# A two-layer binary residual block: upper additions on VectorE in PSUM, and lower additions behind the larger sign

## The chip, the cores and the metric

The kernel runs on 8 cores of one Trainium2 chip. Each core has a TensorE (matrix products into PSUM), a VectorE, a ScalarE and a GpSimd for elementwise work, and a SyncE (SP) that issues the transfers. In this kernel VectorE and ScalarE read PSUM, and GpSimd works on SBUF alone. The engines run side by side and are ordered by semaphores only. Every core does the same program on the same images, with its own 32 of the 256 output channels in the second layer. The metric is the device time of the slowest core in microseconds (us).

## The reference

The block has two 3x3 convolutions with binary inputs and binary weights, each followed by a batch norm over all 32 images, the addition of its input and a maxout:

```python
a1 = binary_activation(x, alpha_a1, beta_a1)                      # alpha * (sign(x - beta) + beta)
out = batchnorm(conv3x3(a1, binarize_weight(w1)), g1, b1)
out = maxout(out + x, pos1, neg1)                                 # pos * relu(v) - neg * relu(-v)
x1 = out
a2 = binary_activation(out, alpha_a2, beta_a2)
out = batchnorm(conv3x3(a2, binarize_weight(w2)), g2, b2)
out = maxout(out + x1, pos2, neg2)
```

x is (32, 256, 28, 28) in f32. The batch norm of the first layer needs the statistics of all images, so the kernel has three phases.

## The kernel before

The channels are two halves of 128 partitions, o = 0 (lower) and o = 1 (upper), 784 pixels each. The first phase convolves all 32 images and keeps the results as int16 in `conv`. The last phase, after the second batch norm, makes the output. The change is in the second phase, a loop over images m, written out by hand for each engine. An engine executes its own instructions in the order in which they are written; who waits for whom is said by semaphores.

For one image m, the second phase does this:

- TensorE, `finish_spread(m, o)` (L466 in `spread`), puts the part of the convolution that depends on position and bias into PSUM, `prod[:, o]`. Where the image's upper half isn't added elsewhere, `finish_input(m)` (L515, four f32 matmuls) first adds x of the upper half to it through an identity. Each half has one buffer in PSUM, so it waits for the normalization of the image before.
- VectorE, `normalize(m, o)` (L945): late = conv * scale + prod, from SBUF and PSUM into SBUF.
- GpSimd, `add_input(m)`: late += x for the lower half (L1159). In one image of four (`upper_by_pool(m)`, m = 1, 5, ..., 29) it also adds the upper half (L1163), and TensorE leaves that image's L515 out.
- ScalarE, `signs2(m)`: two signs of each half, with the positive and the negative slope (L706 into `q`, L708 into `other_sign`, which has two buffers).
- VectorE, `larger_sign(m)` (L951): the larger of both is the binary activation; three images later in the loop.
- SP moves the core's own channels of `late` to `x1` (L366), and loads x three images ahead (`load_half`, L332), each half when its buffer is free.

The second convolution takes images in groups of four (`QUAD`). Group g begins at m = 6 + 4g (`START`), and the group's work is spread over four steps, (m - 6) % 4:

- step 0: TensorE sums the channels of four images (`channel_sums`, L452), VectorE does own branch (L957) and own maxout (L961) of the own channels;
- step 1: VectorE copies the sums (L972); TensorE adds the box sums of the group before (`spread2`, L554);
- steps 1 to 3: GpSimd makes 3x3 box sums out of the copy: hor (L1147) and sums (L1148) behind the image's addition of step 2, box (L1151) behind that of step 3;
- step 2: VectorE copies the finished result z of the group before (L966); step 3: it takes its statistics (L989);
- all steps: TensorE's products of the second convolution (`products2`, L543), 144 matmuls a group.

The statements of VectorE's loop in their order: larger sign of m - 3, normalize (m, 0), own branch, copies, normalize (m, 1), own maxout, statistics.

## Time and profile before

| | us |
|---|---|
| median of 3 runs | 452.75 (452.35 to 453.96) |
| profiled execution | 453.17 |
| its span on the slowest core | 451.4 |
| spans of the eight cores | 447.5 to 451.4 |
| VectorE busy | 405.3 (90%) |
| TensorE matmuls busy | 380.7 (84%) |
| ScalarE busy | 341.3 (76%) |
| GpSimd busy | 164.7 (36%) |

The span runs from the first to the last instruction of the core. "Busy" counts the time in which an instruction of the engine is under way, also the time in which an instruction that has started is held up. The second phase begins near 270 us and its last normalization is at 410. In rows of instructions, the first number is the start in us from the beginning of the span and the second the time in us from the start of the first to the end of the last instruction of the row; two instructions of one engine overlap by some hundredths.

### The profile page before, as it was taken

The page shows a single profiled execution, that of the slowest core. Times are in us where ns is not written, and L with a number is a line of the kernel's source. Part 1 is how long each engine was busy: PE and PEld are TensorE (multiplying, and loading weights), DVE is VectorE, ACT ScalarE, POOL GpSimd, SP SyncE. Part 2 cuts the span into 40 slices and gives each one's busy share as a digit, 9 for nine tenths or more (in the row PEclk, how much of TensorE's full clock was granted, in tenths as well). Part 3 has the DMA queues.
Part 4 walks back from the last instruction along what each step waited for, and adds up shares of the span by engine and source line. Part 5 has one row for each costly group of instructions (what it writes and reads, how often), then busy time and mean ns, then how long its engine had stood idle before and what let it go on. Part 6 is the DMA issues. An engine that isn't in the chain of part 4 may idle for free.

```text
span 451.4 us, 8393 instructions; the slowest of 8 cores (447.5 to 451.4 us)
## 1 busy us (share of the span) xinstructions
PE 380.7 (84%) x3281; PEld 189.4 (42%) x3281; DVE 405.3 (90%) x622; ACT 341.3 (76%) x430; POOL 164.7 (36%) x145
## 2 busy tenths in 40 slices
PE   0299799999999999999999547799879989797962
PEld 0154354555555555555545212244434434343531
DVE  4679999989899898998989976899999999999586
ACT  1988778878788788887856538887979779796055
POOL 7003015240030401204021008558768577595022
PEclk9999899999999999999999855699998999997987
DMA  7976332332423423321060007786665766740006
GB/s 203 339 226 219 110 106 86 130 111 104 144 96 120 144 81 134 134 84 70 13 203 0 0 1 203 222 233 186 204 197 166 239 176 192 209 124 19 3 36 249
DMA packets 18279, 62.22 MB, mean 138 GB/s; under 512 B 2624, under 2 KB 3008, under 8 KB 18112
## 3 DMA queue, kind: packets, MB, share of 16 engines
q1 hardware_dynamic: 17664, 61.45, 43.2%
q8 instruction: 26, 0.43, 0.4%
q10 hardware_dynamic: 576, 0.24, 0.2%
q14 instruction: 13, 0.11, 0.1%
HBM read 55.26 MB, written 3.21 MB: 130 GB/s over the span
## 4 chain that ended last, share of the span: by engine, by line
PE 51%; DVE 24%; POOL 10%; issue 8%; ACT 3%; DMA 3%; SPq 1%; DVEq 0%; POOLq 0%; ACTq 0%
PE prod L500 37%; DVE late L945 6%; DVE q L951 3%; PE term L466 3%; PE prod L515 3%; DMA xs<-x 3%; DVE conv L961 3%; POOL late L1159 2%; PE prod L543 2%; POOL late L1163 2%; POOL hor L1147 2%; DVE late L900 1%; DVE late L915 1%; PE prod L452 1%; POOL box L1151 1%
## 5 line engine op out<-in xcount | busy, mean ns | idle before, releaser
L500 PE MATMUL prod<-q,w1t 128*128 128x392 f16 (+3 forms) x1152 | 204.4, 331 | 0.7 <-ACT w1t L728 0.6
L500 PEld LDWEIGHTS prod<-q,w1t 128*128 128x128 f16 x1152 | 107.4, 98 | 84.9 <-issue 14.1
L706 ACT ACTIVATE q<-late,small 128x784 f16<-128x784 f32 x64 | 66.2, 1035 | 24.0 <-DVE q L951 22.3
L1159 POOL TENSOR_TENSOR late<-late,xs 128x784 f32<-128x784 f32 x32 | 59.8, 1868 | 57.5 <-DVE late L945 56.5
L674 ACT ACTIVATE late<-prod 128x784 int16<-128x784 f32 x64 | 52.6, 823 | 27.8 <-PE prod L500 27.8
L1140 POOL TENSOR_TENSOR vert<-sums 128x420 f16<-128x420 f16 x8 | 7.3, 908 | 177.4 <-ACT sums L686 177.4
L945 DVE SCALAR_TENSOR_TENSOR late<-conv,small,prod 128x784 f32<-128x784 int16 x64 | 64.4, 1020 | 8.0 <-PE prod L466 7.9
L908 DVE TENSOR_TENSOR conv<-conv,late 128x1568 int16<-128x1568 int16 x64 | 66.7, 1042 | 0.1
L915 DVE SCALAR_TENSOR_TENSOR late<-conv,term 128x784 f32<-128x784 int16 x60 | 58.0, 966 | 9.5 <-PE term L466 7.9
L708 ACT ACTIVATE w1t<-late,small 128x784 f16<-128x784 f32 x64 | 65.7, 1027 | 0.0
L900 DVE SCALAR_TENSOR_TENSOR late<-late,prod 128x784 int16<-128x784 int16 x64 | 61.8, 966 | 3.6 <-ACT late L674 3.5
L679 ACT ACTIVATE late<-late 128x784 f32<-128x784 f32 x64 | 54.4, 850 | 3.7 <-DVE late L915 3.7
L642 ACT ACTIVATE q<-xs,small 128x1568 f16<-128x1568 f32 x32 | 54.0, 1687 | 0.7 <-DMA xs<-x 0.7
L515 PE MATMUL prod<-xs,c 128*128 128x392 f32 x96 | 45.0, 599 | 4.5 <-DVE late L945 4.5
L543 PE MATMUL prod<-q,w2t 128*32 128x378 f16 (+3 forms) x792 | 40.9, 347 | 3.2 <-DVE conv L966 3.2
L951 DVE TENSOR_TENSOR q<-q,w1t 128x1568 f16<-128x1568 f16 x32 | 41.4, 1294 | 0.7 <-ACT w1t L708 0.7
L674 ACT ACTIVATE conv<-prod 128x784 int16<-128x784 f32 x32 | 26.4, 824 | 15.8 <-PE prod L500 15.8
L466 PE MATMUL prod<-box,place 64*128 64x392 f16 x136 | 24.2, 368 | 12.0 <-DVE late L945 10.4
L900 DVE SCALAR_TENSOR_TENSOR conv<-conv,prod 128x784 int16<-128x784 int16 x32 | 30.9, 967 | 0.1
L515 PEld LDWEIGHTS prod<-xs,c 128*128 128x128 f32 x96 | 18.9, 218 | 21.3 <-DVE late L945 9.3
L543 PEld LDWEIGHTS prod<-q,w2t 128*32 128x32 f16 x792 | 20.0, 101 | 18.2 <-issue 6.4
L466 PE MATMUL term<-box,place 64*128 64x392 f16 x120 | 20.6, 339 | 3.8 <-DVE late L915 3.8
(164 smaller groups left out, 379.0 us busy)
## 6 DMA issues: line engine op xcount, KB each, us to landing
xs<-x SPq DMA_DIRECT2D x32, 784.0 KB, 4.5
xs<-x SPq DMA_DIRECT2D x64, 392.0 KB, 4.4
conv<-late SPq DMA_DIRECT2D x32, 98.0 KB, 3.8
out<-conv SPq DMA_DIRECT2D x8, 392.0 KB, 2.5
conv<-w SPq DMA_DIRECT2D x6, 384.0 KB, 8.5
conv<-w SPq DMA_DIRECT2D x1, 1152.0 KB, 17.7
c<-const ACTq DMA_DIRECT2D x1, 128.0 KB, 10.1
masks<-rows SPq DMA_DIRECT2D x1, 98.0 KB, 17.3
```

The source lines that it names most:

```text
L466: last = nc.tensor.matmul(bank[:, r, 0:TILE], place[part, n % QUAD, o, :], box[part, n // QUAD, :], start=start, stop=True)
L500: last = nc.tensor.matmul(prod[:, i, r, 0:TILE].rearrange(rc, c=SIDE)[:, part[0], part[1]], w1c[:, GROUP_CHUNKS * i + c, :], window(n, h, ...
L515: nc.tensor.matmul(prod[:, 1, r, 0:TILE], ident32, xs[:, m % X_SLOTS, 1, TILE * r:TILE * r + TILE], start=True, stop=False)
L543: last = nc.tensor.matmul(z2_bank(g, r)[OWN * j:OWN * j + OWN, 0:TILE].rearrange(rc, c=SIDE)[:, part[0], part[1]], w2t[:, h, tap, :], wind ...
L674: nc.scalar.activation(to.rearrange("p (r c) -> p r c", r=2), prod[:, i, :, 0:TILE], ACT.Copy, scale=1.0 / PACK).then_inc(upper_ready, 1)
L706: nc.scalar.activation(inner(m)[:, o, :, :], late[:, slot, o, :].rearrange(rc, c=SIDE), ACT.Sign, bias=bias_sign[:, o:o + 1], scale=scale_ ...
L708: last = nc.scalar.activation(other_sign[:, m % 2, o * PIX:(o + 1) * PIX], late[:, slot, o, :], ACT.Sign, bias=bias_sign[:, o:o + 1], scal ...
L900: stt(to.rearrange("p (r c) -> p r c", r=2), up.rearrange("p (r c) -> p r c", r=2), -PACK, prod[:, i, :, 0:TILE], ALU.mult, ALU.add).then_ ...
L908: tt(whole, whole, hl[:, n % 2, i - 1, :, :].rearrange("p o f -> p (o f)"), ALU.add).then_inc(ready, 1)
L915: stt(z[:, o, :].rearrange("p (r c) -> p r c", r=2), conv[:, n, o, :].rearrange("p (r c) -> p r c", r=2), 1.0, bank[:, :, 0:TILE], ALU.mul ...
L945: stt(late[:, slot, o, :].rearrange("p (r c) -> p r c", r=2), conv[:, m, o, :].rearrange("p (r c) -> p r c", r=2), scale[:, o:o + 1], prod ...
L1159: tt(late[:, slot, 0, :], late[:, slot, 0, :], xs[:, m % X_SLOTS, 0, :], ALU.add).then_inc(x_added, 1)
```

## The change

`upper_by_pool` is renamed `upper_by_vector` and names the same images. For them VectorE adds x of the upper half to `prod[:, 1]` in PSUM (`add_upper`), ahead of the normalization of that half, and ScalarE then takes the upper half first, as in the other images. GpSimd's addition of the lower half of image m also waits until `larger_sign(m - 2)` is done, and where m + 1 begins a group until own maxout is. In VectorE's loop own branch moves ahead of the larger sign, own maxout directly behind it, and the statistics ahead of normalize (m, 1).

```diff
--- before.py
+++ after.py
@@ -227,7 +227,7 @@
 
             return prod[:, 1, 0, :] if g else term[:, 0, :]
 
-        def upper_by_pool(m):
+        def upper_by_vector(m):
 
             return (m - START) % QUAD == QUAD - 1
 
@@ -351,10 +351,10 @@
             for m in range(IMAGES):
                 g, j = m // QUAD, m % QUAD
 
-                for o in (0, 1) if upper_by_pool(m) else (1, 0):
+                for o in (1, 0):
                     if o == 0:
                         sp.wait_ge(x_added, m + 1)
-                    elif upper_by_pool(m):
+                    elif upper_by_vector(m):
                         sp.wait_ge(upper_added, m // QUAD + 1)
                     else:
                         sp.wait_ge(fin_term, 2 * m + 2)
@@ -523,7 +523,7 @@
                 if m:
 
                     pe.wait_ge(fin_used, 2 * m + o - 1)
-                add = o == 1 and not upper_by_pool(m)
+                add = o == 1 and not upper_by_vector(m)
                 if add and m:
                     finish_input(m)
                 spread(prod[:, o, :, :], m, o, start=not add).then_inc(fin_term, 1)
@@ -696,11 +696,9 @@
                     act.wait_ge(q2_used, (m - Q_SLOTS) // QUAD + 1)
                 if m >= 2:
                     act.wait_ge(q2_ready, m - 1)
-                for o in (0, 1) if upper_by_pool(m) else (1, 0):
+                for o in (1, 0):
                     if o == 0:
                         act.wait_ge(x_added, m + 1)
-                    elif upper_by_pool(m):
-                        act.wait_ge(upper_added, m // QUAD + 1)
                     else:
                         act.wait_ge(fin_used, 2 * m + 2)
                     nc.scalar.activation(inner(m)[:, o, :, :], late[:, slot, o, :].rearrange(rc, c=SIDE), ACT.Sign,
@@ -946,6 +944,13 @@
                     conv[:, m, o, :].rearrange("p (r c) -> p r c", r=2), scale[:, o:o + 1], prod[:, o, :, 0:TILE],
                     ALU.mult, ALU.add).then_inc(fin_used, 1)
 
+            def add_upper(m):
+
+                dve.wait_ge(fin_term, 2 * m + 2)
+                dve.wait_ge(half_loaded[1][m % X_SLOTS], 16 * (m // X_SLOTS + 1))
+                tt(prod[:, 1, :, 0:TILE], xs[:, m % X_SLOTS, 1, :].rearrange("p (r c) -> p r c", r=2), prod[:, 1, :, 0:TILE],
+                   ALU.add).then_inc(upper_added, 1)
+
             def larger_sign(m):
                 dve.wait_ge(signs_done, m + 1)
                 tt(inner(m), inner(m), other_sign[:, m % 2, :].rearrange("p (o r c) -> p o r c", o=HALVES, c=SIDE),
@@ -1068,23 +1073,29 @@
             rows(fboxval, ftapval, D_of[1], early=True)
             for m in range(IMAGES + 3 * QUAD):
                 g, step = (m - START) // QUAD, (m - START) % QUAD
+                if step == 0 and 0 <= g < QUADS:
+                    own_branch(g)
                 if 0 <= m - 3 < IMAGES:
                     larger_sign(m - 3)
+                if step == 0 and 0 <= g < QUADS:
+                    own_maxout(g)
                 if m < IMAGES:
                     normalize(m, 0)
-                if step == 0 and 0 <= g < QUADS:
-                    own_branch(g)
                 if step == 1 and 0 <= g < QUADS:
                     copy_channel_sums2(g)
                     if g == QUADS - 1:
                         last_box_sums()
                 if step == 2 and 0 <= g - 1 < QUADS - 1:
                     copy_z2(g - 1)
+                if m < IMAGES and upper_by_vector(m):
+                    add_upper(m)
+                if step == 3 and 0 <= g - 1 < QUADS and m < IMAGES:
+                    statistics2(g - 1)
                 if m < IMAGES:
+                    if upper_by_vector(m):
+                        dve.wait_ge(upper_added, m // QUAD + 1)
                     normalize(m, 1)
-                if step == 0 and 0 <= g < QUADS:
-                    own_maxout(g)
-                if step == 3 and 0 <= g - 1 < QUADS:
+                if step == 3 and 0 <= g - 1 < QUADS and m >= IMAGES:
                     statistics2(g - 1)
             norm_coefficients2()
             ts(diagonal, ident32, scale2, None, ALU.mult).then_inc(diagonal_ready, 1)
@@ -1156,11 +1167,12 @@
                 slot = m % V_SLOTS
                 pool.wait_ge(half_loaded[0][m % X_SLOTS], 16 * (m // X_SLOTS + 1))
                 pool.wait_ge(fin_used, 2 * m + 1)
+                if m >= 2:
+
+                    pool.wait_ge(q2_ready, m - 1)
+                if m + 1 >= START and (m + 1 - START) % QUAD == 0:
+                    pool.wait_ge(x1_ready, (m + 1 - START) // QUAD + 1)
                 tt(late[:, slot, 0, :], late[:, slot, 0, :], xs[:, m % X_SLOTS, 0, :], ALU.add).then_inc(x_added, 1)
-                if upper_by_pool(m):
-                    pool.wait_ge(half_loaded[1][m % X_SLOTS], 16 * (m // X_SLOTS + 1))
-                    pool.wait_ge(fin_used, 2 * m + 2)
-                    tt(late[:, slot, 1, :], late[:, slot, 1, :], xs[:, m % X_SLOTS, 1, :], ALU.add).then_inc(upper_added, 1)
 
             for s in range(Q_SLOTS):
                 nc.gpsimd.memset(q[:, s, :].bitcast(fp32), 0.0).then_inc(zeroed, 1)
```

VectorE, from the statistics at step 3 of a group over step 0 to step 1 of the next. L945 is the normalization, L951 the larger sign, L957 own branch, L961 own maxout, L972 the copy of the channel sums. Before:

```order
L989 BN_STATS zst<-conv 128x6 x2
L951 TENSOR_TENSOR q<-q,w1t 128x2x28x28
L945 SCALAR_TENSOR_TENSOR late<-conv,small,prod 128x784
L957 TENSOR_SCALAR conv<-conv,small 128x784
L945 SCALAR_TENSOR_TENSOR late<-conv,small,prod 128x784
L961 SCALAR_TENSOR_TENSOR conv<-conv,prm 128x784
L951 TENSOR_TENSOR q<-q,w1t 128x2x28x28
L945 SCALAR_TENSOR_TENSOR late<-conv,small,prod 128x784
L972 CAST vert<-term 128x420
L945 SCALAR_TENSOR_TENSOR late<-conv,small,prod 128x784
L951 TENSOR_TENSOR q<-q,w1t 128x2x28x28
```

Now the same place. L943 is the normalization, L951 the new addition, L994 the statistics, L956 the larger sign, L962 own branch, L966 own maxout, L977 the copy:

```order
L943 SCALAR_TENSOR_TENSOR late<-conv,small,prod 128x784
L951 TENSOR_TENSOR prod<-xs,prod 128x2x392
L994 BN_STATS zst<-conv 128x6 x2
L943 SCALAR_TENSOR_TENSOR late<-conv,small,prod 128x784
L962 TENSOR_SCALAR conv<-conv,small 128x784
L956 TENSOR_TENSOR q<-q,w1t 128x2x28x28
L966 SCALAR_TENSOR_TENSOR conv<-conv,prm 128x784
L943 SCALAR_TENSOR_TENSOR late<-conv,small,prod 128x784 x2
L956 TENSOR_TENSOR q<-q,w1t 128x2x28x28
L943 SCALAR_TENSOR_TENSOR late<-conv,small,prod 128x784
L977 CAST vert<-term 128x420
```

The addition is new; the statistics stand ahead of the normalization, own branch ahead of the larger sign, and own maxout ahead of both normalizations of step 0.

GpSimd, steps 2 and 3 of a group and the first image of the next. Before (L1147, L1148 and L1151 are the box sums, L1159 the lower and L1163 the upper addition):

```order
L1147 TENSOR_TENSOR hor<-vert 128x392
L1148 TENSOR_TENSOR sums<-vert,masks 128x392
L1159 TENSOR_TENSOR late<-late,xs 128x784 [waits fin_used,half_loaded00,pool_step]
L1163 TENSOR_TENSOR late<-late,xs 128x784 [waits fin_used,half_loaded10]
L1151 TENSOR_TENSOR box<-hor,sums 128x392
L1159 TENSOR_TENSOR late<-late,xs 128x784 [waits fin_used,half_loaded01,box_ready]
```

Now (L1158, L1159 and L1162 are the box sums, L1175 the lower addition):

```order
L1158 TENSOR_TENSOR hor<-vert 128x392
L1159 TENSOR_TENSOR sums<-vert,masks 128x392
L1175 TENSOR_TENSOR late<-late,xs 128x784 [waits q2_ready,fin_used,x1_ready,half_loaded00,pool_step]
L1162 TENSOR_TENSOR box<-hor,sums 128x392
L1175 TENSOR_TENSOR late<-late,xs 128x784 [waits fin_used,q2_ready,half_loaded01,box_ready]
```

The upper addition is gone, and the additions also wait for `q2_ready` (the larger sign), the one ahead of the last box sum for `x1_ready` (own maxout).

## Rows read from the trace of the kernel before

**Rows 1.** Groups of instructions, 280 to 451 us: busy, mean ns | idle before, releaser
```profile
L706 ACT ACTIVATE q<-late,small 128x784 f16<-128x784 f32 x60 | 62.1, 1035 | 22.3 <-DVE q L951 22.3
...
L951 DVE TENSOR_TENSOR q<-q,w1t 128x1568 f16<-128x1568 f16 x31 | 40.4, 1303 | 0.7 <-ACT w1t L708 0.7
...
L961 DVE SCALAR_TENSOR_TENSOR conv<-conv,prm 128x784 f32<-128x784 f32 x8 | 18.7, 2335 | 0.0
```

**Rows 2.** Timeline of VectorE and GpSimd in one group: start, us, engine, line
```profile
331.10 2.68 DVE L961 SCALAR_TENSOR_TENSOR conv<-conv,prm 128x784 f32<-128x784 f32 x1
331.11 1.84 POOL L1159 TENSOR_TENSOR late<-late,xs 128x784 f32<-128x784 f32 x1
...
333.71 0.96 DVE L951 TENSOR_TENSOR q<-q,w1t 128x1568 f16<-128x1568 f16 x1
...
334.59 1.02 DVE L945 SCALAR_TENSOR_TENSOR late<-conv,small,prod 128x784 f32<-128x784 int16 x1
...
335.54 0.58 DVE L972 CAST vert<-term 128x420 f16<-128x420 f32 x1
...
335.76 1.85 POOL L1159 TENSOR_TENSOR late<-late,xs 128x784 f32<-128x784 f32 x1 [2.80 <-DVE late L945]
...
336.04 1.02 DVE L945 SCALAR_TENSOR_TENSOR late<-conv,small,prod 128x784 f32<-128x784 int16 x1
...
336.98 1.47 DVE L951 TENSOR_TENSOR q<-q,w1t 128x1568 f16<-128x1568 f16 x1
...
349.59 2.69 DVE L961 SCALAR_TENSOR_TENSOR conv<-conv,prm 128x784 f32<-128x784 f32 x1
```

**Rows 3.** Timeline of VectorE, the last group's own channels
```profile
417.28 0.62 DVE L957 TENSOR_SCALAR conv<-conv,small 128x784 f32<-128x784 f32 x1
417.94 1.03 DVE L961 SCALAR_TENSOR_TENSOR conv<-conv,prm 128x784 f32<-128x784 f32 x1
```

**Rows 4.** Timeline of VectorE, images 5 to 11
```profile
290.13 1.98 DVE L951 TENSOR_TENSOR q<-q,w1t 128x1568 f16<-128x1568 f16 x1
...
312.62 2.68 DVE L961 SCALAR_TENSOR_TENSOR conv<-conv,prm 128x784 f32<-128x784 f32 x1
```

**Rows 5.** Timeline at steps 0 and 1, with what ended the wait
```profile
384.45 1.29 DVE L957 TENSOR_SCALAR conv<-conv,small 128x784 f32<-128x784 f32 x1
...
385.27 1.26 POOL L1151 TENSOR_TENSOR box<-hor,sums 128x392 f16<-128x392 f16 x1
...
386.58 0.34 PE L554 MATMUL term<-box,place 64*128 64x392 f16 x1 [0.75 <-POOL box L1151]
...
386.85 1.58 PE L515 MATMUL prod<-xs,c 128*128 128x392 f32 x4
...
388.37 0.34 PE L466 MATMUL prod<-box,place 64*128 64x392 f16 x2
```

**Rows 6.** TensorE at half clock; the last row ends in PEclk, DMA share, GB/s
```profile
278.41 2.95 PE L515 MATMUL prod<-xs,c 128*128 128x392 f32 x4 [0.84 <-DVE late L945]
...
335.67 0.34 PE L466 MATMUL prod<-box,place 64*128 64x392 f16 x2 [1.39 <-DVE late L945]
...
330.00:350.00 20.00, 17.49 (x226) 7.81 (x222) 19.46 (x22) 16.77 (x19) 15.01 (x10) 0.91 0.65 185
```

**Rows 7.** Timeline of the end; L366 to landing, 400 to 430 and 340 to 360
```profile
410.04 1.02 DVE L945 SCALAR_TENSOR_TENSOR late<-conv,small,prod 128x784 f32<-128x784 int16 x1
...
413.44 5.93 PE L543 MATMUL prod<-q,w2t 128*32 128x392 f16 x72 [3.18 <-DVE conv L966]
...
419.15 2.42 PE L452 MATMUL term<-q,sel 128*32 128x420 f16 x48
...
421.77 3.12 PE L543 MATMUL term<-q,w2t 128*32 128x392 f16 x72
...
DMA to landing us min/median/max: 2.1/2.1/3.9
...
DMA to landing us min/median/max: 2.1/4.3/5.0
```

## The prediction

> **What bounds the kernel now.** I read the page's head first: the slowest core's span is 451.4 us and the profiled execution took 453.17 us, so 1.8 us lie outside the span. The groups of lines come next, and in them one thing must catch the eye: in the second phase the same instruction on the same tile has means far above its best. The larger sign (L951) has 1303 ns, own maxout (L961) 2335 ns [rows 1].
>
> The timeline of one group of four images says why [rows 2]. L961 starts at 331.10, GpSimd's L1159 at 331.11. L1159 runs 1.84, to 332.95, and L961 ends at 333.78, 0.83 later. The L951 of 336.98 ends at 338.45, 0.84 after the L1159 of 335.76 has ended at 337.61. Where GpSimd is quiet L951 takes 0.96 [rows 2], L961 1.03 and own branch (L957) 0.62 [rows 3]; beside GpSimd L957 takes 1.29 [rows 5]. So these three don't run beside a GpSimd addition: one waits until the other has ended. L945, which has one tensor in SBUF and one in PSUM, takes 1.02 beside L1159 too (336.04) [rows 2]. The Trainium skill has this as a rule ("SBUF — State Buffer", Who interferes with whom: VectorE and GpSimd share a pair of ports, locked for a whole instruction); by that rule, the trace agrees.
>
> A group lasts 18.49 (331.10 to 349.59) [rows 2]. In it 1.65 is L961's wait, 0.67 L957's, and four L951 at 0.34 make 1.35: about 3.6 of waits for GpSimd, 14.9 of VectorE's own work. VectorE is the bound, but a fifth of its time is waiting.
>
> **What the change removes.** GpSimd's additions now wait for the larger sign that comes next on VectorE. Behind that sign VectorE has two L945, which don't wait for GpSimd, so addition and larger sign hardly meet. A group's last addition also waits for own maxout, and own branch moves ahead of the larger sign, to where GpSimd has finished. I count all 3.6 a group as gone. ScalarE doesn't get later: it already waited for the same larger sign (22.3 in 15 waits), and now does the upper half first, two instructions of 1.03, while GpSimd adds the lower one in 1.84 [rows 1, 2].
>
> **What it adds.** VectorE gets eight additions of xs (SBUF) and prod (PSUM) into PSUM. The trace has none. The nearest row is L945: 1.02, and 0.95 until the next starts (334.59 to 335.54) [rows 2]. From below that is the bound; from above it is L1159's 1.84, the same addition on GpSimd, which is also what it would be if it had to wait. I take 0.95, and 1.05 where the normalization follows directly and waits for its end. A group has then 15.85 of VectorE work. Taking the upper additions from GpSimd gives back 1.84 a group that nobody waited for. TensorE's order stays. On SP's queue the upper half's load now waits for VectorE's addition, which is no later than GpSimd's was. The lower half's load and the move of the own channels are issued behind the later lower addition, some 3 us later; the load is needed two images on, and the last move of a group, behind an addition that ends at T+10.8 in the count below, lands in at most 5.0 [rows 7], T+15.9 with its issue, before own branch at T+16.7. Nothing for both, with 0.8 to spare.
>
> **What is late next.** GpSimd's queue is in order, and the last step of the box sums (L1151) stands behind the addition that now waits for own maxout. Let T be the start of own maxout.
> - It ends at T+1.03. GpSimd starts 0.15 after a VectorE end (335.61 to 335.76) [rows 2]: T+1.18, and ends at T+3.03.
> - VectorE comes to its next larger sign at T + 0.95 + 2 x 0.94 = T+2.83, waits, and ends 0.84 behind GpSimd: T+3.87.
> - L1151 waits for that. In rows 5 it ended 0.79 after the L957 that it waited for (385.74 to 386.53): T+4.66.
> - TensorE waits for L1151 ahead of L554, and behind that stand the four f32 matmuls and the spread that VectorE's next normalization needs: 0.05 to L554, 0.27 to L515, 1.52 to L466, 0.34 for it [rows 5]. T+6.84, and VectorE starts at T+6.88.
> - VectorE would be there at T + 3.79 + 0.94 + 0.50 (L972, 335.54 to 336.04 [rows 2]) = T+5.23. **It stalls 1.65.**
>
> Today L1151 ends at 386.53, five us ahead of the normalization concerned, and TensorE waits only 0.75 for it [rows 5]. In the new order TensorE then runs on without a pause: 96 f16 matmuls (72 take 3.12 [rows 7], so 4.2), four f32 (1.52) and four changes of kind (0.27 each) to the spread of the fourth image, T+13.6; VectorE would add there at about T+13.35. With TensorE's issue pauses I put 0.6 on further stalls, an estimate. Sum: 15.85 + 1.65 + 0.6 = 18.1 against 18.49. Of the 3.6 removed, 0.95 is paid as work and 2.25 comes back as waits for TensorE: **0.4 a group**, 2.0 in five groups.
>
> **The beginning.** Up to image 4 TensorE runs at half clock (L515 x4 takes 2.95 [rows 6], 1.58 at full [rows 5]) and VectorE waits for it, so the addition of image 1 enters in full, 1.05. From image 5 to 11 there are eight waits for GpSimd, from the L951 of 290.13 (1.98 for 0.96) to the L961 of 312.62 (2.68 for 1.03) [rows 4], together 7.6. Against them stand three additions (3.15), the first stall (1.65) and the small ones (0.6): 2.2 less. Since TensorE is at half clock for part of it I keep 1.5, bounds 0 and 3.
>
> **The end.** S is the start of the last normalization, 410.04. Today TensorE waits until 413.44 for the copies of z, does 72 matmuls in 5.93 at half clock where 72 take 3.12 at full, and ends the channel sums at 421.57, S+11.5 [rows 7]. In the new order it is behind by its stall, arrives when the copies are ready (S+3.0), and has no pause before it. Own branch then decides, as it stands ahead of the last larger sign: addition S+2.05 to S+3.9, its DMA lands 2.1 after issue [rows 7], own branch at S+6.1, larger sign to S+7.7, half of the 48 matmuls (1.2) to S+8.9. That is 2.6 less; I take 2.5, bounds 0 and 3.
>
> **The clock.** In each group's stall TensorE pauses 2.2 (T+2.5, where its work for the image ends, to T+4.7). Today it pauses 1.39 ahead of a stretch that brings the granted clock to 0.91 over 20 us: 3.6 us at half clock, 1.8 of work lost [rows 6]. That costs nothing while VectorE is the late one; this cover goes. One or two such stretches: +2.5, bounds 0 and 6 x 1.8.
>
> **Sum.** -1.5 - 2.0 - 2.5 + 2.5 = -3.5, so 449.7 for the profiled execution; the median of 452.75 is 0.4 below its 453.17, so **449.3 us**.
>
> **Rivals.**
> - *The clock falls in every stall.* For it: the pause is longer than today's, regular, and TensorE is on the chain. Against: the groups without such a stretch had pauses as well. Six stretches in place of the 2.5: +8.3, **457.6**. It decides from about four stretches on (-6.0 + 4 x 1.8 is slower). 10%.
> - *The new addition waits for GpSimd.* L1159 runs there from T+12.9 to T+14.7, the addition wants to start at T+13.9: +0.8, seven times, **454.9**. Against: L945. The Trainium skill ("SBUF — State Buffer", Who interferes with whom) says that a VectorE instruction with at most one SBUF input doesn't contend; by that rule this rival falls. 6%.
> - *The change doesn't part them.* Signs and additions still meet; the eight additions (7.6) are paid and little comes back: about **459**. Against: the waits stand on the very signs. 4%.
> - *GpSimd goes first.* L1151 is issued at T+2.99, 0.16 behind L951; at 331.10 GpSimd won with 0.01 against it [rows 2], so a small delay of VectorE turns it. L1151 ends 0.8 earlier, and so does the stall: 5 x 0.8, **445.3**. 10%.
> - *It all comes back.* The loop through L1151 and TensorE is 0.4 longer than counted and the end gives 1.7: -1.5 - 1.7 + 2.5 = -0.7, **452**. 20%.
>
> **Chances.** The forecast has 50%, its own range 446.5 to 452. A measurement tells about 0.5% from no change, so 450.5 and 455.0 are the borders. Faster: 0.38 of the forecast, 0.10 of GpSimd first, 0.05 of the last: 0.53. Same: 0.12, 0.15 and a part of the second: 0.29. Slower: 0.18. The range 445.0 to 455.5 leaves out the two cases above it and little else.
>
> **What would show it.** Own maxout near 1.03, own branch near 0.62, larger signs between 0.96 and 1.05; 18.1 between own maxouts; in each group one VectorE wait of 1.6 for L466, behind a TensorE wait for L1151; additions at 1.02; after the last normalization 72 matmuls in 3.1. The prediction is wrong if larger signs still take 1.5, if the addition takes 1.8, or if the granted clock in the groups falls below 0.9.

## The result: 1.8 us slower, and the profile after

The changed kernel takes **454.55 us** (median of 15 runs, 453.72 to 456.17), the kernel before 452.75 in as many (451.77 to 453.96). The ratio is 1.0042, 95% interval 1.0030 to 1.0054. The forecast was 449.3 and "faster"; the measured time lies inside its range of 445.0 to 455.5, but on the other side of the kernel before. The profiled execution took 454.29; its slowest core, core 7, has a span of 452.4. Now and then an execution lasts 15 us or more longer, with one half of the chip at a lower granted clock (two of ten in one run below); times and ratios here leave such executions out.

Groups of instructions of the changed kernel from 280 to 450 us (busy us, mean ns | idle of the engine before them, with what ended it):

```profile
L943 DVE SCALAR_TENSOR_TENSOR late<-conv,small,prod 128x784 f32<-128x784 int16 x58 | 58.9, 1025 | 16.6 <-PE prod L466 16.0
L956 DVE TENSOR_TENSOR q<-q,w1t 128x1568 f16<-128x1568 f16 x32 | 33.5, 1047 | 0.0
...
L966 DVE SCALAR_TENSOR_TENSOR conv<-conv,prm 128x784 f32<-128x784 f32 x8 | 8.2, 1028 | 0.0
...
L951 DVE TENSOR_TENSOR prod<-xs,prod 128x784 f32<-128x784 f32 x7 | 6.8, 979 | 1.5 <-PE prod L466 1.5
...
L962 DVE TENSOR_SCALAR conv<-conv,small 128x784 f32<-128x784 f32 x8 | 5.0, 625 | 3.7 <-DMA conv<-late 3.7
```

L956 is now the larger sign (mean 1047 ns, against 1303 in [rows 1]), L966 own maxout (1028, against 2335), L962 own branch and L951 the new addition. In the groups VectorE no longer waits for GpSimd (at the end it still does, as shown below), and an addition costs 0.98. The price stands in the first row: normalization (L943) waits 16.0 us for TensorE's spread (L466).

One group of four images in the changed kernel (core 7; start, us, engine, line; rows of less weight left out):

```profile
348.71 1.03 DVE L966 SCALAR_TENSOR_TENSOR conv<-conv,prm 128x784 f32<-128x784 f32 x1
...
349.91 1.86 POOL L1175 TENSOR_TENSOR late<-late,xs 128x784 f32<-128x784 f32 x1 [2.90 <-DVE conv L966]
...
351.54 1.06 DVE L956 TENSOR_TENSOR q<-q,w1t 128x1568 f16<-128x1568 f16 x1
351.72 1.66 POOL L1162 TENSOR_TENSOR box<-hor,sums 128x392 f16<-128x392 f16 x1
...
353.43 0.34 PE L554 MATMUL prod<-box,place 64*128 64x392 f16 x1 [2.06 <-POOL box L1162]
...
353.70 2.29 PE L515 MATMUL prod<-xs,c 128*128 128x392 f32 x4
...
356.48 1.03 DVE L943 SCALAR_TENSOR_TENSOR late<-conv,small,prod 128x784 f32<-128x784 int16 x1 [2.41 <-PE prod L466]
...
361.07 1.03 DVE L943 SCALAR_TENSOR_TENSOR late<-conv,small,prod 128x784 f32<-128x784 int16 x1 [0.56 <-PE prod L466]
...
368.36 1.03 DVE L966 SCALAR_TENSOR_TENSOR conv<-conv,prm 128x784 f32<-128x784 f32 x1
...
386.46 1.03 DVE L966 SCALAR_TENSOR_TENSOR conv<-conv,prm 128x784 f32<-128x784 f32 x1
```

This is the forecast chain in its forecast order: own maxout, GpSimd's lower addition, GpSimd's last box addition (L1162), TensorE's pause for it (2.06), then the input products and VectorE's stall. But the input products (L515 x4) take 2.29 here; at full clock they take 1.58 [rows 5], and then the stall is 1.53. From one own maxout to the next this group lasts 368.36 - 348.71 = 19.65; the group after it, 386.46 - 368.36 = 18.10.

The same difference, read for all whole groups of all eight cores, falls into two classes. (Here and below there are five whole groups per core, from the second own maxout to the seventh.)

| kernel | whole groups, us | longer ones |
|---|---|---|
| before | 18.46 to 18.54 | none of 40 |
| after | 18.07 to 18.10 (17 groups) | 19.56 to 19.68 (23 groups: 2 to 4 per core) |

TensorE's clock in stretches of the changed kernel (core 7; us, PE busy (x), granted clock, DMA share, GB/s):

```profile
331.00:350.00 19.00, 16.80 (x244) 1.00 0.67 198
350.00:370.00 20.00, 17.82 (x238) 0.91 0.67 190
370.00:390.00 20.00, 16.93 (x244) 1.00 0.66 189
390.00:410.00 20.00, 17.50 (x222) 0.91 0.58 163
```

The longer groups are the ones with a half-clock stretch (1.2 in place of 2.4 GHz): 0.91 where a group of 19.65 lies, 1.00 where one of 18.07 or 18.10 does. At the level of 1.00 the group is the forecast 18.1; each fall adds 1.58. In the kernel before, a stretch with 0.91 [rows 6] left its groups at 18.5.

The end of the changed kernel, core 7:

```profile
413.04 1.03 DVE L943 SCALAR_TENSOR_TENSOR late<-conv,small,prod 128x784 f32<-128x784 int16 x1 [1.53 <-PE prod L466]
...
415.13 1.89 POOL L1175 TENSOR_TENSOR late<-late,xs 128x784 f32<-128x784 f32 x1 [2.39 <-DVE q L956]
...
415.82 2.03 DVE L956 TENSOR_TENSOR q<-q,w1t 128x1568 f16<-128x1568 f16 x1
...
419.30 0.63 DVE L962 TENSOR_SCALAR conv<-conv,small 128x784 f32<-128x784 f32 x1 [0.50 <-DMA conv<-late]
419.46 1.25 POOL L1162 TENSOR_TENSOR box<-hor,sums 128x392 f16<-128x392 f16 x1
419.84 1.71 DVE L956 TENSOR_TENSOR q<-q,w1t 128x1568 f16<-128x1568 f16 x1
...
421.60 1.25 PE L452 MATMUL term<-q,sel 128*32 128x420 f16 x24 [1.43 <-DVE q L956]
```

From the last normalization (413.04) to the end of the channel sums (422.85) it takes 9.8; two larger signs are held by GpSimd (2.03 and 1.71 for 0.97), and TensorE waits 1.43 for the second. Only the second is on the path: behind the first, VectorE still waits 0.50 for the transfer.

### The profile page after: what moved, and what is told of

Read it like the earlier page. It is cut to its first block, busy times and chain, and to the rows that moved or that the text cites. A ratio compares the mean times of both kernels' runs of the same rounds, so it can differ in the third digit from the quotient of the medians.

```text
span 452.4 us, 8414 instructions; the slowest of 8 cores (448.6 to 452.4 us)
## 1 busy us (share of the span) xinstructions
PE 380.1 (84%) x3281; PEld 189.4 (42%) x3281; DVE 390.9 (86%) x630; ACT 342.9 (76%) x430; POOL 142.5 (31%) x137
## 4 chain that ended last, share of the span: by engine, by line
PE 56%; DVE 17%; DMA 8%; issue 7%; POOL 6%; ACT 4%; SPq 1%; DVEq 0%; POOLq 0%; ACTq 0%
PE prod L500 37%; PE prod L515 5%; DMA xs<-x 4%; DMA conv<-late 4%; PE term L466 3%; PE prod L543 3%; POOL late L1175 3%; PE term L543 3%; DVE late L943 2%; POOL box L1162 2%; PE prod L466 2%; DVE conv L966 2%; DVE late L898 1%; PE prod L452 1%; DVE late L913 1%
## 5 line engine op out<-in xcount | busy, mean ns | idle before, releaser
L1175 POOL TENSOR_TENSOR late<-late,xs 128x784 f32<-128x784 f32 x32 | 59.5, 1859 | 84.6 <-DVE q L956 42.7
L943 DVE SCALAR_TENSOR_TENSOR late<-conv,small,prod 128x784 f32<-128x784 int16 x64 | 64.8, 1026 | 20.6 <-PE prod L466 19.9
L1151 POOL TENSOR_TENSOR vert<-sums 128x420 f16<-128x420 f16 x8 | 7.2, 906 | 177.8 <-ACT sums L686 177.8
L515 PE MATMUL prod<-xs,c 128*128 128x392 f32 x96 | 45.4, 604 | 5.2 <-DVE late L943 3.9
L543 PE MATMUL prod<-q,w2t 128*32 128x378 f16 (+3 forms) x792 | 38.9, 335 | 0.0
L956 DVE TENSOR_TENSOR q<-q,w1t 128x1568 f16<-128x1568 f16 x32 | 33.5, 1047 | 0.0
L466 PE MATMUL prod<-box,place 64*128 64x392 f16 x136 | 24.5, 366 | 6.3 <-DVE late L943 4.6
L515 PEld LDWEIGHTS prod<-xs,c 128*128 128x128 f32 x96 | 18.6, 215 | 20.7 <-DVE late L943 10.1
L466 PE MATMUL term<-box,place 64*128 64x392 f16 x120 | 20.4, 337 | 4.0 <-DVE late L913 4.0
```

The lines of the kernel that those rows point to most:

```text
L466: last = nc.tensor.matmul(bank[:, r, 0:TILE], place[part, n % QUAD, o, :], box[part, n // QUAD, :], start=start, stop=True)
L515: nc.tensor.matmul(prod[:, 1, r, 0:TILE], ident32, xs[:, m % X_SLOTS, 1, TILE * r:TILE * r + TILE], start=True, stop=False)
L543: last = nc.tensor.matmul(z2_bank(g, r)[OWN * j:OWN * j + OWN, 0:TILE].rearrange(rc, c=SIDE)[:, part[0], part[1]], w2t[:, h, tap, :], wind ...
L943: stt(late[:, slot, o, :].rearrange("p (r c) -> p r c", r=2), conv[:, m, o, :].rearrange("p (r c) -> p r c", r=2), scale[:, o:o + 1], prod ...
L1175: tt(late[:, slot, 0, :], late[:, slot, 0, :], xs[:, m % X_SLOTS, 0, :], ALU.add).then_inc(x_added, 1)
```

## Where the time went

The medians over the cores of four stretches of the profiled executions account for it. The last column is an experiment told below, in which no group has a half-clock stretch. "Image 11" is the start of its second normalization; a median of the whole isn't exactly the sum of the medians of its parts.

| stretch, us | before | after | after, pause filled |
|---|---|---|---|
| first normalization to image 11 | 46.8 | 46.6 | 45.6 |
| image 11 to the last normalization | 92.4 | 94.6 | 90.4 |
| last normalization to the end of the channel sums | 10.3 | 9.8 | 9.9 |
| first normalization to VectorE's end | 175.7 | 177.6 | 172.4 |

From the end of the channel sums to that of the last box spread every kernel but one takes 6.89. I went into the experiments with this theory (A): the groups do what was forecast; the pause that TensorE makes for the late box sum brings the clock down two to four times per core, each time on the path, and that is more than the change gains. The rivals: (B) the falls of the clock come on their own, and the pause has nothing to do with them; (C) the added waits or the new order cost VectorE or GpSimd time elsewhere.

## Experiments: taking the change apart

**The additions alone.** The kernel before, with the upper additions on VectorE and neither the waits nor the new order.

```diff
+                if m < IMAGES and upper_by_vector(m):
+                    add_upper(m)
+                    dve.wait_ge(upper_added, m // QUAD + 1)
                 if m < IMAGES:
                     normalize(m, 1)
...
-                if upper_by_pool(m):
-                    pool.wait_ge(half_loaded[1][m % X_SLOTS], 16 * (m // X_SLOTS + 1))
-                    pool.wait_ge(fin_used, 2 * m + 2)
-                    tt(late[:, slot, 1, :], late[:, slot, 1, :], xs[:, m % X_SLOTS, 1, :], ALU.add).then_inc(upper_added, 1)
```

> The kernel before with only the first part of the change: VectorE adds the eight upper halves in PSUM; no new waits on GpSimd, VectorE's order as before. Theory A: the additions on VectorE cost 0.95 us a group and leave GpSimd 1.84 us sooner at its box step, so own maxout is held up less (0.8 instead of 1.65): groups of about 17.6 us against 18.5, time 447 to 450. Rival (the additions themselves are the loss, being work on the engine that bounds): groups of 19.4, time 458 to 460.

Measured: 446.32 us, ratio 0.983 (0.9801 to 0.9858), a little better than expected. (Each ratio is to the kernel before, timed beside the run.) Groups last 17.68 to 17.73 on all cores. Core 3, 280 to 450 us:

```profile
L956 DVE TENSOR_TENSOR q<-q,w1t 128x1568 f16<-128x1568 f16 x32 | 40.1, 1255 | 0.7 <-ACT w1t L706 0.7
...
L966 DVE SCALAR_TENSOR_TENSOR conv<-conv,prm 128x784 f32<-128x784 f32 x8 | 12.2, 1522 | 0.0
...
L951 DVE TENSOR_TENSOR prod<-xs,prod 128x784 f32<-128x784 f32 x7 | 6.8, 966 | 0.0
```

VectorE still waits for GpSimd here (own maxout 1522, larger sign 1255), but own maxout far less than the 2335 of [rows 1], since GpSimd has 1.84 less to do in each group. So the additions alone gain some 7 us: by the traces' medians about 5 between the second own maxout and the last normalization, 1.6 at the end and 1 at the beginning. TensorE doesn't wait for a box sum at all, and no group has a half-clock stretch.

**The waits and the order alone.** The changed kernel with the upper additions taken from VectorE and put back on GpSimd, behind the lower ones; its waits and its order stay.

```diff
                 tt(late[:, slot, 0, :], late[:, slot, 0, :], xs[:, m % X_SLOTS, 0, :], ALU.add).then_inc(x_added, 1)
+                if upper_by_vector(m):
+                    pool.wait_ge(half_loaded[1][m % X_SLOTS], 16 * (m // X_SLOTS + 1))
+                    pool.wait_ge(fin_used, 2 * m + 2)
+                    tt(late[:, slot, 1, :], late[:, slot, 1, :], xs[:, m % X_SLOTS, 1, :], ALU.add).then_inc(upper_added, 1)
```

> The changed kernel with its first part undone: the eight upper additions are back on GpSimd, behind the lower addition of the same image, ahead of the box step; the new waits and VectorE's new order stay. Theory A: the box step comes 1.2 to 1.8 us later behind own maxout, TensorE pauses over 3 us in each group and VectorE stalls 3.5: groups of 19.4 at full clock and 21 with a fall, time 460 to 468. Rival (the waits alone bring the gain, the additions eat it): groups of 17.5 or less, time under 450.

Measured: 469.16, ratio 1.0335 (1.0301 to 1.0369), a little worse than expected. Core 6 in one group:

```profile
360.89 0.51 PE L554 MATMUL prod<-box,place 64*128 64x392 f16 x1 [3.42 <-POOL box L1160]
...
361.32 2.84 PE L515 MATMUL prod<-xs,c 128*128 128x392 f32 x4
...
364.48 1.03 DVE L945 SCALAR_TENSOR_TENSOR late<-conv,small,prod 128x784 f32<-128x784 int16 x1 [2.95 <-PE prod L466]
```

With one more addition in front of the box sum TensorE's pause grows to 3.42, the half-clock products to 2.84 and the stall to 2.95. Of the two halves of the change it is the waits, with the order that came with them, that cost; no run here parts these two.

## Experiments: the pause

**Box sums one step earlier.** The changed kernel; GpSimd's last box addition no longer stands behind the addition that waits for own maxout.

```diff
                 if step and 0 <= g < QUADS - 1:
-                    box_sums(QUADS + g, step - 1)
+                    for part in ((0,), (1, 2), ())[step - 1]:
+                        box_sums(QUADS + g, part)
```

> The changed kernel with one edit: GpSimd makes the last step of a group's box sums directly behind the two before it, so ahead of the addition that waits for own maxout. Theory A (the time is lost in the chain own maxout, addition, box step, TensorE, normalization, and in the half-clock stretches that TensorE's pause in it brings): TensorE's 2.1 us pause and VectorE's 1.5 us stall at step 1 go, groups take about 16.6 us with hardly a fall of the clock in them instead of 18.1 or 19.7, and the time falls by 10 to 14 us, to 441 to 445. Theory B (the gain was lost to the transfers that own branch now waits for, and to half clock that comes anyway): groups stay at 18 or more, 452 to 455.

Measured: 442.87, ratio 0.9755 (0.9721 to 0.9789). TensorE no longer waits for a box sum, 39 of the 40 groups last 16.76 to 16.81 and one 17.55 (there own branch waits 1.34 for its transfer). So with the same added waits and order the kernel is 10 us faster than before, once nothing that TensorE needs soon stands behind them. That answers rival C for the groups. It holds at the end: there this kernel takes 9.8 as the changed one does, the one with the additions alone 8.7. What is left shows on core 6:

```profile
360.35 0.93 POOL L1162 TENSOR_TENSOR box<-hor,sums 128x392 f16<-128x392 f16 x1
360.36 1.34 DVE L962 TENSOR_SCALAR conv<-conv,small 128x784 f32<-128x784 f32 x1
```

Own branch now waits for the box addition that started 0.01 ahead of it: 1.34 for 0.62. Where its transfer lands later it starts later and waits less.

**Products into the pause.** The changed kernel; TensorE does 24 products of the next group ahead of the box spread.

```diff
+                if step == 1 and 0 <= g < QUADS:
+                    products2(g, range(0, 3))
                 if step == 1 and 0 <= g - 1 < QUADS:
                     spread2(g - 1, (0, 1) if g - 1 < QUADS - 1 else (1,))
...
-                if step == 1 and 0 <= g < QUADS:
-                    products2(g, range(0, 3))
```

> The changed kernel with one edit on TensorE: at step 1 the 24 matmuls of the group's first products stand ahead of the wait for the box sums instead of behind the normalization's spread. The box step and everything ahead of it are as in the changed kernel. Theory A: TensorE's pause shrinks from 2.1 to about 1.0, VectorE's first stall stays at 1.5, the small later stalls go: groups of 17.6, and with the shorter pause the granted clock falls in fewer than one in five groups instead of in 23 of 40; time 446 to 449. If the falls don't come from the pause, they stay in about every second group at 1.6 us each: 450 to 452.

Measured: 447.97, ratio 0.9871 (0.9844 to 0.9897). The waits for the box fall to 1.0 to 1.3, and no input product behind them runs at half clock. Of the groups 32 last 17.57 to 17.60. In one group per core, the third of the five on each, there is 0.1 to 1.4 more: own branch, at that group's end, waits for the transfer of the own channels, 0.01 to 1.29, and a core with a longer wait has a longer group.

That run moves useful work as well as filling the pause, so it does not yet separate the clock from the rest. The next does.

**The pause filled with products that nobody needs.** Nothing is moved; seven float32 products stand ahead of the box spread.

```diff
+                if step == 1 and 0 <= g - 1 < QUADS - 1:
+                    for _ in range(7):
+                        nc.tensor.matmul(term[:, 1, TILE:512], ident32, ident32[:, 0:512 - TILE], start=True, stop=True,
+                                         skip_group_check=True)
                 if step == 1 and 0 <= g - 1 < QUADS:
                     spread2(g - 1, (0, 1) if g - 1 < QUADS - 1 else (1,))
```

> The changed kernel with seven extra matrix products (float32 128x128 by 128x120, the identity by a part of itself, into columns of a PSUM bank that nothing reads) just ahead of the box spread of each group of four, where TensorE stands 2.0 to 2.1 us waiting for GpSimd's box sums. No work is moved, nothing waits for the extra products. From the input product (1.58 for two of 392 columns) one of 120 columns is estimated at 0.24, so seven take 1.7 and end before the wait does. Theory A (the fall of the clock after the pause is what turned the forecast gain into a loss; it comes because TensorE stood idle): no group has a half-clock stretch, all whole groups last 18.1, and the 2 to 4 stretches of 1.58 per core go: 448.5 to 451.0, against 454.5 for the changed kernel. Rival B (the clock falls by itself every 20 us or so, whatever TensorE does in the pause): groups of 19.66 stay, 453.8 to 455.5. Rival C (the extra products end too late or heat the engine): every group longer than 18.1 at full clock, 455 or more.

Measured: 451.65, ratio 0.9982 (0.9966 to 0.9998); all 40 groups last 18.07 to 18.10. The products start an accumulation in a bank whose sums of z2 are still open, and the output comes out changed. (The Trainium skill, "PSUM — Partial Sum Buffer", PSUM: the matmul accumulator, says that starting one clears the marks of the whole bank, so that the next product overwrites. The changed output agrees; nothing else here tests it, and no run shows the sums themselves.) The time is read apart from that. It is 0.65 above theory A's range: from the end of the channel sums to the end of the last box spread this kernel takes 8.64, all others 6.89, because in the last group the extra products stand on the path. So once more without that group (the condition is `QUADS - 2`):

> The changed kernel with the seven extra products in TensorE's pause for six groups, not for the last one, where in the first filler run they stood on the path to the end (from the end of the channel sums to the end of the last box spread it had 8.64 us, all other kernels 6.89). The output differs from the reference's, since the extra products share a bank with sums that are still open. Theory A (in the first filler run all 40 whole groups lasted 18.07 to 18.10, so the falls of the clock had cost 4.9 per core, and 1.75 of that came back as extra work at the end): 451.65 less 1.75, 449.3 to 450.5. Rival B (the 1.75 was only the place where a delay of other origin showed, or the clock now falls in the last stretch): 451.0 to 452.5.

Measured: 450.77, ratio 0.9939 (0.9917 to 0.9962), that is 449.0 to 451.0 against the median of 452.75; the median is 0.3 above theory A's range, and the interval covers all of it. One group on core 7 (L970 is own maxout here):

```profile
361.78 1.02 DVE L970 SCALAR_TENSOR_TENSOR conv<-conv,prm 128x784 f32<-128x784 f32 x1
...
366.51 0.34 PE L554 MATMUL prod<-box,place 64*128 64x392 f16 x2 [0.33 <-POOL box L1166]
366.78 1.58 PE L515 MATMUL prod<-xs,c 128*128 128x392 f32 x4
```

And its clock in two of the stretches shown above of the changed kernel:

```profile
331.00:350.00 19.00, 18.55 (x240) 1.00 0.74 210
350.00:370.00 20.00, 19.57 (x269) 1.00 0.73 203
```

The box spread starts 4.7 after own maxout, as it did (348.71 to 353.43); the granted clock stays at 1.00, and again all 40 groups last 18.07 to 18.10. Rival B falls: the clock fell because TensorE stood idle. That the output is changed is not the reason, as the two runs before these, whose output is right, have no half-clock stretch in their groups either. In the medians over the cores the falls cost 177.6 - 172.4 = **5.2 us**, by the ratios 1.03%, 4.7 us.

## Experiments: beginning and end

**Own branch behind the larger sign.** At the beginning own branch waits for the transfer of the own channels, on core 7 more than on the others (0.7 to 1.8 there):

```profile
292.05 0.63 DVE L962 TENSOR_SCALAR conv<-conv,small 128x784 f32<-128x784 f32 x1 [2.64 <-DMA conv<-late]
```

```diff
-                if step == 0 and 0 <= g < QUADS:
-                    own_branch(g)
                 if 0 <= m - 3 < IMAGES:
                     larger_sign(m - 3)
                 if step == 0 and 0 <= g < QUADS:
+                    own_branch(g)
                     own_maxout(g)
```

> The changed kernel with the own branch of a group back behind the larger sign of its step, ahead of the own maxout; all else as changed. Theory A (the forecast gain at the beginning of 1.5 was lost because the own branch of group 0 now waits 2.64 us for the transfer of the own channels, and 0.5 at the last group): the larger sign of 0.97 covers part of it, the beginning gains 1.0 to 1.7 and the end up to 0.5, groups stay at 18.1 and 19.66: 452.3 to 453.6. Rival B (the transfer is waited for, but TensorE or GpSimd would be late then anyway): 454.0 to 455.2. In either case the number of half-clock stretches may differ from the changed kernel's by one per core, 1.58.

Measured: 453.0 (median of eight executions), ratio 1.002 (1.0007 to 1.0033), in the range of theory A. The first wait is down from 0.7 to 2.6 on the eight cores to 0 to 1.0, and the beginning up to the second own maxout is 1.0 shorter; the end is 0.7 shorter (9.05), but groups are 0.1 longer (18.18 to 18.21, and 19.72 to 19.80 with a fall; 23 such again). So the wait for the transfer was worth 1.7 at both ends together, of which the groups take about 0.6 back: 1.0 by the ratios.

**The end, freed from the waits.** The changed kernel; the lower additions of the last three images don't wait for VectorE.

```diff
-                if m >= 2:
+                if 2 <= m < IMAGES - 3:
                     pool.wait_ge(q2_ready, m - 1)
-                if m + 1 >= START and (m + 1 - START) % QUAD == 0:
+                if START - 1 <= m < IMAGES - 3 and (m + 1 - START) % QUAD == 0:
```

> The changed kernel, with GpSimd's lower additions of the last three images no longer waiting for the larger sign (nor for the own maxout). Theory A (at the end the added waits ate the gain: the last normalization to the end of the channel sums is 9.8 in the changed kernel, 8.7 in the run with the additions alone, because GpSimd's last box sums fall on the last larger signs, 2.03 and 1.71 instead of 0.97): 1.0 to 1.5 less at the end, 453.0 to 453.8. Rival B (the end is bounded by the transfer of the last own channels or by TensorE's products): no gain, 454.2 to 455.0. The number of half-clock stretches may differ by one per core, 1.58 (on half of the cores under 1 us in the median), so the end is read from the trace first.

Measured: 456.41, ratio 1.0071 (1.0054 to 1.0088): slower, against my expectation. The last stretch does shorten, to 8.7, but only on four cores; on the other four it is 10.3 to 10.4, and the 72 products there take 4.78 to 4.79 where 3.12 is full clock. The pause ahead of them is 2.03 to 2.05 on all eight. And the group of image 29 grows by 2.2, to 20.25 without a fall: its freed addition meets own branch and a larger sign (core 2):

```profile
405.77 1.84 POOL L1175 TENSOR_TENSOR late<-late,xs 128x784 f32<-128x784 f32 x1
405.98 2.06 DVE L962 TENSOR_SCALAR conv<-conv,small 128x784 f32<-128x784 f32 x1
...
407.57 1.25 POOL L1162 TENSOR_TENSOR box<-hor,sums 128x392 f16<-128x392 f16 x1
407.95 1.70 DVE L956 TENSOR_TENSOR q<-q,w1t 128x1568 f16<-128x1568 f16 x1
```

So the additions that the waits hold back are those that would otherwise hold VectorE. The same edit on the best version below:

> The version with box sums two parts earlier and the own branch behind the larger sign (437.33), with the additions of the last three images freed as in the run beside it. No groups change (16.18). Theory A (the waits cost 1.1 at the end there too, where the stretch from the last normalization to the end of the channel sums is 9.6): 435.8 to 436.8. Rival B (in this version the end is bounded by something else): 437.0 to 437.8.

Measured: 439.47, ratio 0.9697 (0.967 to 0.9724), above both ranges that I had expected, and 1.2 us slower by the ratios than without it (0.967, told in the next section), though the two intervals overlap. The last stretch is 8.7 on all cores, 0.9 less, but the group of image 29 lasts 17.78 instead of 16.18 and the step behind it 0.9 more. And with the very last addition alone freed:

> The version with box sums two parts earlier and the own branch behind the larger sign, with GpSimd's lower addition of the very last image alone freed from its wait for the larger sign. With three freed, the stretch from the last normalization to the end of the channel sums fell on all cores from 9.6 to 8.7, but the group of image 29 grew from 16.18 to 17.78 and the step behind by 0.9, since the freed additions of images 29 and 30 met the own branch and a larger sign. Theory A (each freed addition costs VectorE what it meets, and only the last one is worth it, because it lets the last box sums start earlier): groups all 16.18, own maxout of group 6 to the last normalization 5.3, last stretch 8.7 to 8.9, 0.7 to 0.9 less than the version beside: a ratio of 0.965 (436.3 to 437.0 on a median before of 452.7). Rival B (freed or not, the last addition meets the larger sign next to it, and the time is only moved into the stretch before): no gain, ratio 0.967 to 0.969.

Measured: 438.36, ratio 0.9669 (0.9647 to 0.9691): nothing gained. The last stretch is 9.62, as without it. The rival I had written down holds: the addition now goes ahead of a larger sign, which waits 1.45 for it (core 4).

```profile
396.98 3.73 POOL L1175 TENSOR_TENSOR late<-late,xs 128x784 f32<-128x784 f32 x2 [1.01 <-DVE q L956]
...
399.11 2.42 DVE L956 TENSOR_TENSOR q<-q,w1t 128x1568 f16<-128x1568 f16 x1
```

## Experiments: what the waits are worth, and a faster version

**Additions and early box sums, without the waits.** The edit to the box sums, on the kernel with the additions alone.

> The kernel before with two things: the upper additions by VectorE in PSUM (the run with the addition alone gave 446.32, groups of 17.69), and GpSimd's box sums finished one step earlier. GpSimd's additions don't wait for the larger sign. Theory A (the earlier box sums gained 11.6 us on the changed kernel only because the added waits had made GpSimd late; here TensorE doesn't wait for the box at all): 445.6 to 447.2, groups of 17.5 to 17.9. Rival B (the early box sums are worth something by themselves): 443 to 445. Rival C (box sums now fall on VectorE's larger sign and hold it): 447.5 to 450.

Measured: 448.23, ratio 0.9918 (0.9902 to 0.9935), in the range of rival C: groups are 0.1 longer (17.78 to 17.84) and the last stretch is 10.3 instead of 8.7 on seven of the eight cores, where the 72 products run in part at half clock. So up to 1.7 us of this loss is the clock at the end. Four kernels with the additions on VectorE then stand in a square (ratio to the kernel before):

| | box sums as they were | one step earlier |
|---|---|---|
| no added waits, old order | 0.983 | 0.992 |
| added waits, new order | 1.004 | 0.976 |

The waits with their order lose 2.1% with the box sums behind them and gain 1.6% with them out of the way; the early box sums lose 0.9% without the waits and gain 2.9% with them.

**Box sums placed where VectorE is quiet.** The changed kernel with GpSimd's first box addition at step 1 and the other two at step 2, and own branch behind the larger sign (that edit is as shown above and left out here).

```diff
                 if step and 0 <= g < QUADS - 1:
-                    box_sums(QUADS + g, step - 1)
+                    for part in ((0, 1), (2, 3), ())[step - 1]:
+                        box_sums(QUADS + g, part)
...
                     tt(hor[:, :, :], band(vert, left), band(vert, left + 1), ALU.add)
+                if part in (None, 2):
                     tt(right_sums, band(vert, left + 2), masks[:, :, :], ALU.add).then_inc(pool_step, 1)
                     pool.wait_ge(pool_step, step + 3)
-                if part in (None, 2):
+                if part in (None, 3):
```

> The changed kernel with box sums two parts earlier (first addition behind GpSimd's lower addition at step 1, the two others at step 2) and the own branch back behind the larger sign. The run with box sums one step earlier gave 442.87 and groups of 16.78, in which the own branch took 1.31 to 1.34 instead of 0.62 beside the last box addition. Theory A (with the wait for the box gone VectorE's own time bounds the groups, and the collision of 0.7 is the last thing on it): groups of 16.1 to 16.4, 439.5 to 441.5. Rival B (the collision only moves to the larger sign of another step, or TensorE's chain sets the group now): groups of 16.6 to 16.9, 442.0 to 443.5.

Measured: **437.33 us, ratio 0.967** (0.9656 to 0.9685), the fastest here, 15 us below the kernel before and 17 below the changed one, and better than I expected. 37 of 40 groups last 16.17 to 16.28, the other three up to 16.98; in these own branch waits for its transfer. Core 3, where a group ends:

```profile
354.25 1.01 DVE L943 SCALAR_TENSOR_TENSOR late<-conv,small,prod 128x784 f32<-128x784 int16 x1
354.36 0.93 POOL L1162 TENSOR_TENSOR box<-hor,sums 128x392 f16<-128x392 f16 x1
355.18 0.97 DVE L956 TENSOR_TENSOR q<-q,w1t 128x1568 f16<-128x1568 f16 x1
...
356.07 0.62 DVE L962 TENSOR_SCALAR conv<-conv,small 128x784 f32<-128x784 f32 x1
```

And its normalizations, 280 to 450 us:

```profile
L943 DVE SCALAR_TENSOR_TENSOR late<-conv,small,prod 128x784 f32<-128x784 int16 x58 | 58.6, 1021 | 2.6 <-PE prod L466 2.4
```

The box addition runs beside a normalization and ends as the larger sign begins; own branch is back at 0.62, and VectorE waits 2.4 for the spread where it waited 16.0.

## Why the prediction was wrong, point by point

- *What the change removes: 3.6 a group.* Right in kind, 0.3 too large. In a whole group own maxout falls by 1.66 and own branch by 0.67, as counted, but the four larger signs together from 4.9 to 4.0, not by 1.35. (Over the phase: own maxout 1028 ns, own branch 625, larger sign 1047.)
- *What it adds: 0.95 for an addition.* Right: 0.98. L951 reads one tensor in SBUF and one in PSUM. A GpSimd addition was under way beside each of the 64 on the eight cores, and none took over 0.98, so that rival fell; that its 454.9 is near the measured time is chance. The rule as the prediction words it there, "at most one SBUF input", is too wide: own branch has one and takes 1.29 beside GpSimd for 0.62 [rows 5]. The Trainium skill ("SBUF — State Buffer", Who interferes with whom) states it for instructions outside the 2-port modes of VectorE.
- *What is late next.* Right in mechanism: TensorE's pause was put at 2.2 and is 2.06, VectorE's stall at 1.65 and is 1.53, the group at 18.1 and is 18.07 to 18.10 at full clock. Each of the two filler runs shows such groups 40 times in 40. That the sum meets the hundredth is in part luck: VectorE's own work is 0.4 more than the 15.85 counted, and the further stalls are 0.3 where 0.6 was put.
- ***The clock: +2.5.* This step failed, by 2.7.** The mechanism was named, its count was not: I took one or two stretches at 1.8 over the whole phase and gave no row for that count; the kernel before shows one per core in the five groups. Now there are 2 to 4 per core in them, at 1.58 each, and 5.2 us in all with what falls ahead of and behind them. In the kernel before the pause was 1.39 [rows 6], now it is 2.06 to 2.08 in each group but the first, where it is 1.75 to 2.36; "the groups without a stretch had pauses as well" set a shorter pause against a longer one. The rival "in every stall" (10%) was nearer in what it said, and too high in its six.
- ***The end: -2.5.* Failed, by 2.0.** The last stretch went from 10.3 to 9.8. The S+11.5 was read on core 4, the slowest [rows 7], whose 72 products ran at half clock for nearly all of their 5.93; six of the eight cores of the same execution have 9.9 to 10.3. Another core of the kernel before, core 7:

```profile
409.05 1.01 DVE L945 SCALAR_TENSOR_TENSOR late<-conv,small,prod 128x784 f32<-128x784 int16 x1
...
412.44 4.79 PE L543 MATMUL prod<-q,w2t 128*32 128x392 f16 x72 [3.17 <-DVE conv L966]
...
417.05 2.30 PE L452 MATMUL term<-q,sel 128*32 128x420 f16 x48
```

  That is 10.3, from 409.05 to 419.35. At full clock the old order needs 8.7, as the run with the additions alone shows on all cores. The new order was forecast at 8.9 and needs 9.8: the last larger sign is held by the last box addition (0.74), which the forecast put at nothing without a reason, and own branch starts at S+6.3 where S+6.1 was counted. So 1.2 of the miss lies in the stretch as it was before and 0.9 in the new one. Freeing the additions moved that cost; no run here removed it.
- *The beginning: -1.5.* Too large by 1.2: 46.8 to 46.6. Without a fall of the clock in a group it is 45.6, so 1.0 of the miss is the clock again. The rest is small, though one step of it failed: the transfers were put at nothing, and own branch waits 0.7 to 2.6 for the first one.
- *The sum.* With no falls the measured stretches give 172.4 - 175.7 = -3.3; the terms without the clock had -6.0. That difference of 2.7, most of it the end, and the 2.7 of the clock make, to a tenth, the 5.3 between 449.3 and 454.55.
- *Its signs of right and wrong.* It gave the granted clock below 0.9 in the groups as a sign against it. The clock over 20 us was 0.91 in a stretch with a fall, and that was enough to lose: the bound was set too low.

Not settled: why a fall comes in some groups and not in others with the same pause. The length of the pause doesn't decide it. In the kernel with the additions alone TensorE waits 2.31 at the end, and the products behind it run at full clock on all cores (core 3):

```profile
408.38 3.12 PE L543 MATMUL prod<-q,w2t 128*32 128x392 f16 x72 [2.31 <-DVE conv L971]
```

In the kernel that has the early box sums besides, it waits as long at the same place, and on seven of eight cores the clock falls (core 1):

```profile
407.54 4.78 PE L543 MATMUL prod<-q,w2t 128*32 128x392 f16 x72 [2.31 <-DVE conv L971]
```

Nor is it settled what the end would be worth if no larger sign met GpSimd.

## What to carry to other kernels

A wait added on an in-order queue delays everything behind it: before adding one, find the instruction behind it that another engine needs soonest, and move that first. Here the same waits, with their order, cost 2.1% or gained 1.6% by that alone. An average granted clock hides the price of a fall, which is paid only where the engine is on the path: count the falls per group and per core, as two classes of one interval. And read a term off the median core, not off the slowest, when the slowest is slow for a passing reason.

## What the runs showed of the hardware

- TensorE's granted clock fell after pauses of 1.75 to 2.36 (2.06 to 2.08 in four groups of five) in 23 of 40 groups, in none of 80 where seven useless products cut the pause to about 0.33 (0.25 to 0.62), and in none of 40 in the kernel with the additions alone, where TensorE doesn't wait for the box sum. A single pause at the end brought a fall on none of eight cores in one kernel and on seven of eight in another, 2.30 to 2.32 long in both; one of 2.03 to 2.05 on four of eight in a third, and one of 3.17 to 3.19 on all eight in the kernel before.
- VectorE's addition with one input in SBUF and one in PSUM, written to PSUM, took 0.97 to 0.98 for 128x784 with a GpSimd addition under way beside each of 64. Own branch, with its one input and its output in SBUF, took up to 1.36 beside a box addition and 2.04 to 2.22 beside a lower addition, for 0.62 alone.
- The larger sign beside GpSimd took up to 2.42 for 0.97. The wait is for the whole instruction of the other engine, whichever started first: in the changed kernel the box addition that starts 0.18 behind a larger sign takes 1.66, for 0.93 where nothing holds it.
